# Edge layer of a four-layer GNN kernel: destination rows scattered group by group, node part kept in DRAM over the edge loop and normalised behind it

## The chip, the cores and the metric

One core of a Trainium2 chip runs the whole program in one launch. The metric is the device time of that launch in microseconds; of before there are three timed runs and one profiled execution. The program uses all engines: TensorE (PE), VectorE (DVE), ScalarE (ACT), GpSimd (POOL) and SyncE (SP, which only issues DMAs).

## The reference

A graph of 3125 nodes and 53125 edges, sorted by destination, with 96 features per node, goes through four layers, each `x = x + layer(relu(layernorm(x)))`. The change touches the second one:

```python
def _mlp(h, W, b, gamma, beta):
    h = jax.nn.relu(h @ W + b)
    mu = jnp.mean(h, axis=0)
    var = jnp.mean(jnp.square(h - mu), axis=0)
    return gamma * (h - mu) * jax.lax.rsqrt(var + EPS) + beta
node_feat = _mlp(x, W_node, b_node, g_node, beta_node)
edge_feat = _mlp(edge_attr, W_edge, b_edge, g_edge, beta_edge)
message = jnp.concatenate([x[row], x[col], edge_feat], axis=1)
message = _mlp(message, W_msg, b_msg, g_msg, beta_msg)
agg = jax.ops.segment_sum(message, col, num_segments=node_feat.shape[0])
return agg + node_feat
```

## The kernel before, in words

Nodes lie as B = 25 blocks of P = 125 lanes, taken in NG = 5 groups of G = 5 blocks (a group of one node tensor is 125x480 floats, a whole one 125x2400). The edge layer has a start, a loop over NCH = 85 chunks, and an end.

**Start.** After the layer norm (L671) PE transposes h and makes three products, group by group, into two alternating PSUM buffers (`products`, L1182): Q for the destination side, P for the source side, NF for the node part. VectorE empties each group: Q into H and P into Y by `copy_to` (L816), NF by `relu_to_y` (L785). `prod_psum` counts products made and `prod_used` products emptied; both count through the whole program. Ahead of the first copy VectorE writes ones into the edge inputs (memset, L819, which waits for the lent counts' store `ct_stored`), compares neighbouring destinations (L821, L822, which wait for their load) and computes row indices (L824 to L836), of which `row_of` says where each destination's first and last edge lies. Behind Y's copies it takes Y's largest magnitude (L842), which goes once through PE (L1307), splits Y into two halves of 16 bits (L854, L855), waits for P's store, and batch-normalises NF over all nodes and adds it to X (L790 to L811, L865). SP's queue holds, in this order, the stores of Q (L390) and P (L392), the load of the source indices (L394), the first edge attributes, and the first rows of F (L409); all of an engine's DMAs are issued in program order. POOL, when all of H is there (`pq_ready` 1), scatters its 25 blocks into F at each destination's first edge (L495), gathers the lanes' first Q rows (L501) and then the loop's source rows.

**Loop.** POOL gathers 5 or 4 blocks of source rows of P a chunk, 345 in all (L512), into a ring of four slots; it may begin chunk i when chunk i-3 has been scanned (`s_step`) and squared. The remaining source rows come from PE by one-hot matmuls (L1360, L1361) whose hots VectorE makes (L881). Per chunk VectorE adds (L916, L920), carries Q along runs (L891), adds (L929, which makes z ready) and scans the messages (L905); SP loads F and stores the running sums S. The source steps of `load_src(0)` may not be loaded before `node_part_done`, since NF lies in the same memory; this whole piece of memory, `CT_lent`, belongs to the edge counts, of which 6 of 25 blocks were stored to DRAM at the program's start ("lent").

**End.** VectorE makes 25 tail hots (L947) and copies five groups of tails (L950). POOL, when S is stored, fetches the last row of each destination, 25 blocks (L523). When they have landed, VectorE sums them up, normalises and adds to X (L953 to L971), and layer 3 starts: layer norm, parameter rows (L447, used at L981), products, attention. SP brings the lent counts back (L443) as soon as the loop is through with their memory; the attention's first pass needs them.

```python
            pool.wait_ge(pq_ready, 1)
            sp.wait_ge(node_part_done, 1)
            load_src(0)
```

## Time and profile before

| | us |
|---|---|
| median of three runs | 1804.15 (1803.9 to 1805.33) |
| the profiled execution | 1797.0 |
| its span, first to last instruction | 1795.2 |
| busy in the span: PE, VectorE, POOL, ScalarE | 1352.4, 1294.3, 795.8, 730.6 |

The span is what the trace covers. In its timelines each row begins with the start from the span's begin and the length; a row with xN merges N instructions. Idle time before an instruction stands in brackets with what ended it.

### The profile page before, as it was taken

What the parts mean: (1) busy time and instruction counts of PE and PEld (TensorE: products, weight loads), DVE (VectorE), ACT (ScalarE), POOL (GpSimd) and SP (SyncE); (2) the same over time, 40 slices, a digit from 0 to 9 for tenths busy, and PEclk for the clock granted to TensorE, in tenths of its full rate; (3) what the DMA queues carried; (4) which work ended last, traced back from release to release, by engine and by line L of the source; (5) the groups of instructions that cost most, each with busy time, mean ns of one, the idle gap of its engine ahead of it and who ended that gap; (6) DMA issues with size and microseconds to landing.
All of it is one profiled execution on the core that took longest, in us unless ns stands there. A gap on an engine that the chain in (4) does not pass through costs nothing.

```text
span 1795.2 us, 24710 instructions
## 1 busy us (share of the span) xinstructions
PE 1352.4 (75%) x6711; PEld 846.5 (47%) x6711; DVE 1294.3 (72%) x3751; ACT 730.6 (41%) x1254; POOL 795.8 (44%) x639
## 2 busy tenths in 40 slices
PE   3666667289898956699999999999505578877592
PEld 3333333245554546467776677767404332222351
DVE  8899999532323165879988999898445999996515
ACT  0477777234343420123333333333100579888100
POOL 5132232000000006888888888888530378887000
PEclk9888888689999975699999999999555589899696
DMA  0011111333232003244444444444320000000001
GB/s 22 29 45 44 48 44 35 116 113 110 71 106 70 23 13 82 65 109 123 119 118 118 121 124 120 118 119 124 110 75 5 0 1 1 0 1 1 3 1 27
DMA packets 94347, 115.45 MB, mean 64 GB/s; under 512 B 44685, under 2 KB 86470, under 8 KB 94271
## 3 DMA queue, kind: packets, MB, share of 16 engines
q1 hardware_dynamic: 60926, 84.38, 14.7%
q0 software_dynamic: 33344, 30.15, 7.7%
q8 instruction: 36, 0.59, 0.1%
q14 instruction: 41, 0.33, 0.1%
HBM read 63.71 MB, written 50.29 MB: 64 GB/s over the span
## 4 chain that ended last, share of the span: by engine, by line
DVE 43%; PE 24%; DMA 13%; issue 10%; POOL 5%; ACT 3%; DVEq 1%; SPq 1%; ACTq 0%; POOLq 0%
PE PS L1206 11%; DMA running_sums<-arena 7%; DVE arena L618 6%; DVE PS L1020 4%; DVE arena L619 4%; DVE X L619 4%; DMA arena<-src_part,counts_T 4%; DVE arena L1041 4%; POOL arena L512 3%; DVE arena L905 3%; DVE arena L881 2%; PE PS L1182 2%; PE PS L1244 2%; DVE arena L891 2%; POOL arena L523 2%
## 5 line engine op out<-in xcount | busy, mean ns | idle before, releaser
L512 POOL DMA_INDIRECT arena<-src_part,counts_T x345 | 437.9, 1269 | 105.2 <-issue 73.5
L533 POOL TENSOR_TENSOR arena<-arena 125x500 f32<-125x500 f32 (+1 forms) x175 | 196.2, 1152 | 134.1 <-ACT arena L1574 133.2
L1206 PE MATMUL PS<-counts_T,arena 125*96 125x500 f16 (+1 forms) x1050 | 213.8, 360 | 7.8 <-DVE arena L711 7.8
L1420 PE MATMUL PS<-arena 125*97 125x500 f32 (+1 forms) x350 | 179.0, 617 | 41.3 <-DVE arena L1041 34.8
L495 POOL DMA_INDIRECT dst_part_at_first_edge<-arena,row_of x25 | 34.7, 1387 | 391.5 <-DVEq L838 384.2
L1206 PEld LDWEIGHTS PS<-counts_T,arena 125*96 125x96 f16 x1050 | 118.8, 125 | 105.3 <-issue 32.4
L1549 ACT ACTIVATE arena<-arena 125x480 f32<-125x480 f32 x85 | 51.3, 604 | 266.7 <-DVE arena L929 266.7
L1360 PE MATMUL PS<-arena,counts_T 125*96 125x500 f16 x380 | 150.0, 395 | 12.1 <-DVE arena L881 12.1
L618 DVE TENSOR_SCALAR arena<-arena 125x125 bf16<-125x125 int16 x588 | 156.6, 266 | 2.1 <-PE PS L1139 1.5
L486 POOL DMA_INDIRECT arena<-dst_runs,row_of x50 | 71.9, 1439 | 186.1 <-ACT arena L1483 168.4
L743 DVE TENSOR_TENSOR arena<-PS,arena 125x384 f32<-125x384 f32 (+1 forms) x21 | 10.8, 515 | 192.1 <-PE PS L1217 192.1
L1361 PE MATMUL PS<-arena,counts_T 125*96 125x500 f16 x380 | 146.3, 385 | 0.0
L905 DVE SCALAR_TENSOR_TENSOR arena<-arena 125x96 f32<-125x96 f32 x424 | 133.5, 315 | 4.2 <-issue 3.0
L891 DVE SCALAR_TENSOR_TENSOR arena<-arena 125x96 f32<-125x96 f32 x424 | 133.9, 316 | 0.8 <-issue 0.3
L1333 PEld LDWEIGHTS PS<-W,counts_T 96*125 96x125 f32 x850 | 110.2, 195 | 39.3 <-issue 35.6
L1154 PE MATMUL PS<-arena 125*125 125x500 f16 x296 | 91.3, 454 | 46.8 <-DVE X L619 37.4
L1420 PEld LDWEIGHTS PS<-arena 125*97 125x97 f32 x350 | 52.5, 185 | 154.4 <-DVE arena L1041 136.3
L881 DVE TENSOR_SCALAR arena<-counts_T,node_id 125x500 f16<-125x500 int16 x380 | 123.4, 389 | 2.4
L1574 ACT ACTIVATE arena<-arena 125x500 f32<-125x500 f32 (+1 forms) x175 | 115.1, 659 | 14.7 <-PE PS L1420 14.5
L1041 DVE SCALAR_TENSOR_TENSOR arena<-PS,counts_T 125x500 f32<-125x500 f32 (+1 forms) x175 | 107.5, 618 | 18.6 <-ACT PS L1582 18.2
L1508 ACT ACTIVATE counts_T<-PS 125x500 f16<-125x500 f32 (+1 forms) x157 | 92.1, 586 | 69.5 <-PE PS L1154 69.0
L1154 PE MATMUL PS<-X,arena 125*125 125x500 f16 x292 | 87.6, 449 | 39.0 <-DVE arena L619 38.0
(300 smaller groups left out, 2771.0 us busy)
## 6 DMA issues: line engine op xcount, KB each, us to landing
dst_part_at_first_edge<-zeros SPq DMA_DIRECT2D x120, 166.0 KB
arena<-dst_part_at_first_edge SPq DMA_DIRECT2D x85, 234.4 KB
running_sums<-arena SPq DMA_DIRECT2D x85, 234.4 KB
arena<-src_part,counts_T POOLq DMA_INDIRECT x345, 4.3
counts_T<-src_last_steps SPq DMA_DIRECT2D x21, 244.1 KB
lent_counts<-counts_T SPq DMA_DIRECT2D x1, 4577.6 KB
counts_T<-lent_counts SPq DMA_DIRECT2D x1, 4577.6 KB
arena<-edge_attr_T SPq DMA_DIRECT2D x104, 7.8 KB
```

Source lines behind the costliest of these rows:

```text
L512: pool.indirect_dma_start(out=Z[:, slot, k, :], out_offset=None, in_=P_dram, in_offset=bass.IndirectOffsetOnAxis(ap=src_idx[:, i * G + k:i ...
L533: pool.tensor_tensor(v, v, dst_rows[:, k % 2, 0, 0:nn], ALU.add).then_inc(att_added, 1)
L618: dve.tensor_scalar(onehotL[:, r, :], iota_w[:, 0:P], keyL[:, s:s + 1], None, ALU.is_equal)
L881: dve.tensor_scalar(src_hot[hot_slot(q, b)], src_16, node_id[:, b:b + 1], None, ALU.is_equal).then_inc(src_hots, 1)
L891: dve.scalar_tensor_tensor(QB[:, slot, k, :], prev, same[:, bass.ds(i * G + k, 1)], Dr[:, slot, k, :], ALU.mult, ALU.add).then_inc(q_step, 1)
L905: dve.scalar_tensor_tensor(SO[:, slot, k, :], prev, same[:, bass.ds(i * G + k, 1)], y, ALU.mult, ALU.add).then_inc(s_step, 1)
L1041: dve.scalar_tensor_tensor(att[:, j % SLOTS, 0:nn], EXPS[j % ESLOTS][:, 0:nn], WEIGHT_BOUND, CT[:, i, n0:n0 + nn], ALU.min, ALU.mult).then ...
L1154: pe.matmul(PS[0:P, bass.ds(regs[j], B * W)], onehotL[:, hot(s), :], onehotR[hot(s)], start=False, stop=True, skip_group_check=True).then_ ...
L1206: last = pe.matmul(PS[0:D, 512 * (k % 2):512 * (k % 2) + nn], SPL[:, s, b, :] if isinstance(b, int) else SPL[:, s, bass.ds(b, 1), :].rearr ...
L1360: pe.matmul(gathered, PH[:, 0, b, :], src_hot[hot_slot(q, b)], start=b == 0, stop=False)
L1361: pe.matmul(gathered, PH[:, 1, b, :], src_hot[hot_slot(q, b)], start=False, stop=b == B - 1).then_inc(src_hots_used, 1)
L1420: pe.matmul(PSO[k % 2][:, 0:nn], HS[:, i, :], att[:, j % SLOTS, 0:nn], start=i == 0, stop=i == B - 1).then_inc(att_psum, 1)
```

## The change

It does the following.

- VectorE computes the row indices first, then empties H, and only then does the memset and the comparison.
- POOL scatters each group of H as soon as that group is emptied (`prod_used`), not when all five are.
- NF is emptied by ScalarE, and stored to a new DRAM tensor by SP. PE makes NF's products after the exchange of Y's largest magnitude.
- Behind the loop SP loads NF back, into the same place, ahead of the lent counts; VectorE batch-normalises it behind the tail copies, with PE's sums and ScalarE's root moved along. Only then may the lent counts return.
- `load_src(0)` waits for NF's store instead of for the finished node part. A row that the two batch norms shared is kept apart (`sq_row`).

```diff
+EDGE_PRODUCTS = 2 * NG + 3 * (len(PB) + 1)
+        NF_dram = nc.dram_tensor("node_part", [N, D], fp32).ap()
...
             for c in range(3):
                 load_attr(0, c)
+            sp.wait_ge(prod_used, EDGE_PRODUCTS + 3 * NG + 1)
+            sp.dma_start(NF_dram.rearrange("(b p) c -> p b c", p=P), NF).then_inc(nf_stored, 16)
             load_dst(0, 0)
-            sp.wait_ge(node_part_done, 1)
+            sp.wait_ge(nf_stored, 16)
             load_src(0)
...
             sp.wait_ge(rpart_psum, NCH)
+            sp.dma_start(NF, NF_dram.rearrange("(b p) c -> p b c", p=P)).then_inc(nf_back, 16)
+            sp.wait_ge(node_part_done, 1)
             sp.dma_start(CT_lent, CT_dram).then_inc(ct_back, 16)
...
-            pool.wait_ge(pq_ready, 1)
+            pool.wait_ge(last_idx, 1)
             for k in range(5):
                 pool.wait_ge(d_zero[k], 16 * ZERO_GROUPS)
             for b in range(B):
+                if b % G == 0:
+                    pool.wait_ge(prod_used, EDGE_PRODUCTS + b // G + 1)
                 pool.indirect_dma_start(out=F_dram, out_offset=bass.IndirectOffsetOnAxis(ap=row_of[:, 0, b:b + 1].bitcast(u32), axis=0),
...
-            pool.wait_ge(pq_ready, 3)
+            pool.wait_ge(prod_psum, EDGE_PRODUCTS + 3 * NG + 1)
...
-            dve.wait_ge(ct_stored, 16)
-            dve.memset(ea, 1.0).then_inc(ea_ones, 1)
-            dve.wait_ge(ld_dst, 16)
-            link(dve.tensor_copy(dst_first[:, :], dst_sb[:, 0:1]))
-            dve.tensor_tensor(same[:, 1:T], dst_sb[:, 1:T], dst_sb[:, 0:T - 1], ALU.is_equal).then_inc(q_step, 1)
-
             link(dve.tensor_scalar(lnm[:, :], deg[:, :], 0.5, 1.0e6, ALU.is_lt, ALU.mult))
...
             dve.wait_ge(last_idx, 1)
 
+            products(copy_to(H))
+            dve.engine_nop().then_inc(pq_ready, 1)
+            dve.wait_ge(ct_stored, 16)
+            dve.memset(ea, 1.0).then_inc(ea_ones, 1)
+            dve.wait_ge(ld_dst, 16)
+            link(dve.tensor_copy(dst_first[:, :], dst_sb[:, 0:1]))
+            dve.tensor_tensor(same[:, 1:T], dst_sb[:, 1:T], dst_sb[:, 0:T - 1], ALU.is_equal).then_inc(q_step, 1)
+
             floor_div(lnm[:, :], upto_pos[:, 0, :], T)
...
-            products(copy_to(H))
-            dve.engine_nop().then_inc(pq_ready, 1)
             products(copy_to(Y))
...
-            products(relu_to_y)
-            dve.engine_nop().then_inc(pq_ready, 1)
             dve.wait_ge(prod_psum, n_prod[0] + 1)
...
-            dve.wait_ge(ld_p, 16 * 8)
+            n_prod[0] += NG
             dve.wait_ge(p_stored, 16)
...
-            batch_norm(NF, Y, ROWS[:, 0:1, :], ROWS[:, 1:2, :],
-                       use=lambda bl: link(dve.tensor_tensor(X[:, bl, :], X[:, bl, :], NF[:, bl, :], ALU.add)),
-                       then=squares_summed)
-            dve.engine_nop().then_inc(node_part_done, 1)
+            dve.engine_nop().then_inc(y_free, 1)
...
             products(tails)
+
+            dve.wait_ge(ld_p, 16 * 8)
+            dve.wait_ge(nf_back, 16)
+            batch_norm(NF, Y, ROWS[:, 0:1, :], ROWS[:, 1:2, :],
+                       use=lambda bl: link(dve.tensor_tensor(X[:, bl, :], X[:, bl, :], NF[:, bl, :], ALU.add)))
+            dve.engine_nop().then_inc(node_part_done, 1)
             dve.wait_ge(last_here, 16 * B)
...
-            products(5, D + 1)
             pe.wait_ge(top_ready, 4)
...
             n_prod[0] += 1
+            products(5, D + 1)
...
-            sums_over_lanes(0, 1)
             pe.wait_ge(prod_used, n_prod[0])
...
+            pe.wait_ge(prod_used, n_prod[0])
+            sums_over_lanes(0, 1)
             sums_over_lanes(0)
...
-            n_prod[0] += 3 * NG + 1
-            root(bn_rows[:, 1:2, :])
+            n_prod[0] += 2 * NG + 1
+            act.wait_ge(ct_stored, 16)
+            for g in range(NG):
+                act.wait_ge(prod_psum, n_prod[0] + 1)
+                act.wait_ge(prod_used, n_prod[0])
+                act.activation(NF[:, G * g:G * g + G, :], PO[n_prod[0] % 2][0:P, :, 0:D], ACT.Relu).then_inc(prod_used, 1)
+                n_prod[0] += 1
...
             chunks(act, edge_step)
+            root(bn_rows[:, 1:2, :])
             root(bn_rows[:, 1, :])
```

VectorE ahead of the loop, from the end of the layer norm to H's copies (`arena<-PS`), before:

```order
L671 SCALAR_TENSOR_TENSOR arena<-arena,lnv 125x480 x4
L819 MEMSET counts_T 5x2500 [waits ct_stored]
L821 COPY dst_first<-arena 125x1 [waits ld_dst]
L822 TENSOR_TENSOR arena<-arena 125x424 [waits dve_chain]
L824 TENSOR_SCALAR lnm<-deg 125x25
...
L828 CAST row_of<-lnm 125x25 [waits dve_chain]
...
L836 TENSOR_TENSOR valid<-valid,lnm 125x25 [waits dve_chain]
L816 COPY arena<-PS 125x480 [waits prod_psum,dve_chain]
L816 COPY arena<-PS 125x480 [waits prod_psum] x4
L838 ISA [waits prod_used]
```

and now:

```order
L680 SCALAR_TENSOR_TENSOR arena<-arena,lnv 125x480 x4
L823 TENSOR_SCALAR lnm<-deg 125x25
...
L827 CAST row_of<-lnm 125x25 [waits dve_chain]
L821 COPY arena<-PS 125x480 [waits prod_psum,last_idx]
L821 COPY arena<-PS 125x480 [waits prod_psum] x4
L831 ISA [waits prod_used]
L833 MEMSET counts_T 5x2500 [waits ct_stored]
L835 COPY dst_first<-arena 125x1 [waits ld_dst]
...
L843 TENSOR_TENSOR valid<-valid,lnm 125x25 [waits dve_chain]
L821 COPY arena<-PS 125x480 [waits prod_psum,dve_chain]
```

The memset, the comparison and the second half of the index arithmetic have moved from ahead of H's five copies to between H's and Y's.

POOL at the scatters of H (into `dst_part_at_first_edge`), before:

```order
L495 DMA dst_part_at_first_edge<-arena,row_of 53125x96 [waits d_zero2,d_zero3,d_zero1,d_zero4,d_zero0,pq_ready]
L495 DMA dst_part_at_first_edge<-arena,row_of 53125x96 x24
L501 DMA arena<-dst_part,dst_first 125x96 [waits q_step,q_stored]
L512 DMA arena<-src_part,counts_T 125x96 [waits ld_idx,pq_ready,p_stored]
```

and now:

```order
L504 DMA dst_part_at_first_edge<-arena,row_of 53125x96 [waits d_zero3,d_zero2,d_zero4,d_zero1,prod_used,d_zero0,last_idx]
L504 DMA dst_part_at_first_edge<-arena,row_of 53125x96 x4
L504 DMA dst_part_at_first_edge<-arena,row_of 53125x96 [waits prod_used]
L504 DMA dst_part_at_first_edge<-arena,row_of 53125x96 x4
...
L510 DMA arena<-dst_part,dst_first 125x96 [waits q_step,q_stored]
L521 DMA arena<-src_part,counts_T 125x96 [waits ld_idx,prod_psum,p_stored]
```

The first scatter waits for the indices and the first emptied group, each further five for the next group; the first loop gather waits for the products instead of for the emptied node part.

VectorE behind the loop, from the tail hots to the last rows' arithmetic, before:

```order
L947 TENSOR_SCALAR arena<-arena,lnv 125x125 x24
L950 COPY arena<-PS 125x480 [waits prod_psum] x5
L953 TENSOR_TENSOR arena<-arena,valid 125x2400 [waits last_here,prod_used]
L954 TENSOR_TENSOR arena<-arena 125x2400 [waits dve_chain]
```

and now:

```order
L942 TENSOR_SCALAR arena<-arena,lnv 125x125 x24
L945 COPY arena<-PS 125x480 [waits prod_psum] x5
L797 TENSOR_REDUCE bn_rows<-counts_T 125x96 [waits nf_back,ld_p,prod_used]
L806 TENSOR_SCALAR bn_rows<-PS 125x96 [waits bn_sum]
L807 TENSOR_TENSOR counts_T<-counts_T,bn_rows 125x2400 [waits dve_chain]
L808 TENSOR_TENSOR arena<-counts_T 125x2400 [waits dve_chain]
L797 TENSOR_REDUCE bn_rows<-arena 125x96 [waits dve_chain]
...
L951 TENSOR_TENSOR X<-X,counts_T 125x480 [waits dve_chain]
...
L954 TENSOR_TENSOR arena<-arena,valid 125x2400 [waits last_here]
L955 TENSOR_TENSOR arena<-arena 125x2400 [waits dve_chain]
```

The batch norm of the node part (23 instructions, `bn_rows<-counts_T` to the last `X<-X,counts_T`) stands between the tail copies and the wait for the last rows.

## Rows read from the trace of the kernel before

**Rows 1.** The page: costliest groups, line engine op xcount | busy, mean ns | idle before, releaser

```profile
L512 POOL DMA_INDIRECT arena<-src_part,counts_T x345 | 437.9, 1269 | 105.2 <-issue 73.5
```

**Rows 2.** The waits, 760 to 1267 us: engine line <- releaser: us in total, times, longest

```profile
POOL arena L512 <- issue: 67.4, 221, 0.3
...
DVE arena L920 <- DMA arena<-src_part,counts_T: 42.2, 46, 2.7
```

**Rows 3.** The timeline, POOL, 683 to 762 us: start us, us, instruction, [idle before <-releaser]

```profile
683.21 1.23 POOL L495 DMA_INDIRECT dst_part_at_first_edge<-arena,row_of  x1 [384.19 <-DVEq L838]
...
690.74 1.19 POOL L495 DMA_INDIRECT dst_part_at_first_edge<-arena,row_of  x1 [0.30 <-issue]
...
719.72 2.78 POOL L495 DMA_INDIRECT dst_part_at_first_edge<-arena,row_of  x1 [0.30 <-issue]
722.80 2.39 POOL L495 DMA_INDIRECT dst_part_at_first_edge<-arena,row_of  x1 [0.30 <-issue]
725.50 1.23 POOL L501 DMA_INDIRECT arena<-dst_part,dst_first  x1 [0.30 <-issue]
727.03 1.22 POOL L512 DMA_INDIRECT arena<-src_part,counts_T  x1 [0.31 <-issue]
...
731.60 1.69 POOL L512 DMA_INDIRECT arena<-src_part,counts_T  x1 [0.31 <-issue]
...
760.30 1.21 POOL L512 DMA_INDIRECT arena<-src_part,counts_T  x1 [0.30 <-issue]
```

**Rows 4.** The timeline, VectorE (DVE), 664 to 744 us

```profile
664.82 2.14 DVE L819 MEMSET counts_T<- 5x2500 f32 x1 [0.46 <-issue]
...
674.15 1.22 DVE L816 COPY arena<-PS 125x480 f32<-125x480 f32 x2
...
692.01 0.66 DVE L816 COPY arena<-PS 125x480 f32<-125x480 f32 x1 [1.44 <-PE PS L1182]
...
706.66 2.72 DVE L855 SCALAR_TENSOR_TENSOR counts_T<-arena,p_scales,counts_T 125x2400 f16<-125x2400 f32 x1
...
713.50 4.16 DVE L790 TENSOR_REDUCE bn_rows<-counts_T 125x96 f32<-125x2400 f32 x1 [4.12 <-DMA src_part<-arena]
...
721.47 2.66 DVE L801 TENSOR_TENSOR arena<-counts_T 125x2400 f32<-125x2400 f32 x1
...
743.31 0.66 DVE L929 TENSOR_TENSOR arena<-arena 125x480 f32<-125x480 f32 x1
```

**Rows 5.** The timeline, PE's products before the loop

```profile
668.24 2.42 PE L1182 MATMUL PS<-weights,arena 97*125 97x96 f32 x20 [0.78 <-ACT arena L1449]
...
674.86 28.06 PE L1182 MATMUL PS<-weights,arena 97*125 97x96 f32 x130 [4.20 <-DVE arena L816]
```

**Rows 6.** The timeline, SP's queue before the loop

```profile
682.25 0.27 SPq L390 DMA_DIRECT2D dst_part<-arena  x1
...
695.00 15.44 SPq L394 DMA_DIRECT2D counts_T<-src_runs  x1
```

**Rows 7.** The chain of waits: start us, us, what; two transfers of 125x25x96 floats

```profile
314.23 14.68 DMA X<-x
...
692.75 20.65 DMA src_part<-arena
```

**Rows 8.** Behind the loop: timelines of POOL, VectorE and SP, the chain (1320.82)

```profile
1284.26 1.34 POOL L523 DMA_INDIRECT arena<-running_sums,row_of  x1 [3.90 <-DMA running_sums<-arena]
...
1320.82 5.92 DMA arena<-running_sums,row_of
...
1293.99 0.66 DVE L950 COPY arena<-PS 125x480 f32<-125x480 f32 x1 [1.44 <-PE PS L1374]
...
1366.03 0.25 DVE L981 TENSOR_TENSOR W<-weights,node_row_params 96x96 f32<-96x96 f32 x1
...
1279.56 0.86 SPq L443 DMA_DIRECT2D counts_T<-lent_counts  x1
```

**Rows 9.** The windows, 354 to 360 us: last columns PE's clock, DMA share, GB/s

```profile
354.00:360.00 6.00, 1.46 (x14) 1.29 (x12) 4.92 (x9) 0.00 (x0) 0.00 (x0) 0.99 0.31 127
```

More of the change, by code:

```diff
@@ L174, in build_program @@
         take(P, G * D)
-        msq = same[:, 0:D]
+        sq_row, msq = same[:, 0:D], same[:, 105:105 + D]
         dst_sb = QB[:, :, :, :].rearrange("p s k c -> p (s k c)")[:, 0:T].bitcast(i32)
@@ L260, in build_program @@
         zeros_set = sem("zeros_set")
+        nf_stored, nf_back = sem("nf_stored"), sem("nf_back")
         ct_done, ct_stored, ct_back = sem("ct_done"), sem("ct_stored"), sem("ct_back")
@@ L782, in _ @@
             layer_norm(known=True)
-            def relu_to_y(bl, ps, g):
-                dve.tensor_scalar(NF[:, bl, :], ps, 0.0, None, ALU.max).then_inc(prod_used, 1)
             n_bn = [0]
@@ L792, in sum_nodes, with batch_norm @@
                 dve.wait_ge(bn_sum, n_bn[0])
-            def batch_norm(v, square, gamma, beta, use, then=None):
+            def batch_norm(v, square, gamma, beta, use):
                 mean, scale = bn_rows[:, 0:1, :], bn_rows[:, 1:2, :]
@@ L803, in batch_norm @@
                 dve.tensor_scalar(scale, PS[0:P, 0:D].unsqueeze(1), 1.0 / N, BN_EPS, ALU.mult, ALU.add).then_inc(var_ready, 1)
-                if then:
-                    then()
                 rsqrt(scale)
@@ L958, in _ @@
             dve.wait_ge(sq_read, 1)
-            link(dve.tensor_copy(mean, PS[0:P, 0:D]))
-            link(dve.tensor_scalar(bn_rows[:, :, :], bn_rows[:, :, :], 1.0 / E, None, ALU.mult))
+            link(dve.tensor_scalar(mean, PS[0:P, 0:D], 1.0 / E, None, ALU.mult))
+            link(dve.tensor_scalar(scale, sq_row, 1.0 / E, None, ALU.mult))
             link(dve.tensor_tensor(msq, mean, mean, ALU.mult))
```

5 lines of the change are left out of this document (1 added, 4 removed).

## The prediction

> **What bounds the kernel now.** I read the profile in this order: the costliest groups, the waits inside the edge loop, then engine by engine the stretch before the loop (660 to 765 us) and the stretch behind it (1265 to 1370 us), and the chain of waits for transfers.
>
> The loop's gathers are 345 POOL instructions of 1269 ns with 105.2 us of idle before them [rows 1], 0.30 us each, which is 543 of the 1795.2 us of the span. In the waits of the loop POOL's longest single idle is 0.3 us and most of it has no releaser, while VectorE waits 46 times for a gather to land [rows 2]. So POOL is never held in the loop: the loop ends as early as POOL starts it, and what VectorE, ScalarE or PE save inside it changes nothing. VectorE only has to stay inside the slack of three chunks that the ring of gathered rows gives.
>
> POOL comes to its first gather at 727.03 because it scattered 25 rows of H first, from 683.21 to 725.50, and made one gather in between [rows 3]. It began those when all five groups of H were copied. A scatter takes 1.19 us and 0.30 us of gap; 25 make 37.3 us, and 42.3 were used. 2.8 us of the other 5 are two scatters stretched to 2.78 and 2.39 us [rows 3], while VectorE ran the batch norm's two passes over 125x2400 (one is in [rows 4]). The rest, about 2.2 us, fell on the split that ends at 709.4 [rows 4]. The first gathers show the same stretch: three of 1.65 to 1.69 us, of which one stands in [rows 3], so 1.4 us more.
>
> Behind the loop POOL bounds again. It fetches 25 blocks of last rows from 1284.26, issues the last at 1320.82, and this lands 5.92 us later, at 1326.7 [rows 8]. VectorE has nothing to do from 1294.65, the end of its last tail copy, until then [rows 8]: a hole of 32 us. PE, ScalarE and the DMA queues have larger ones.
>
> **The change, part by part.** Times are places on the trace before.
>
> *Index arithmetic first.* VectorE's layer norm ends at 664.4, where the memset's 0.46 us of idle begins [rows 4]. Before, the memset (2.14 us) and the wait for the destinations came next, and the first copy of H started at 674.15. PE had two groups ready since 670.7: it made 20 pieces in 2.42 us from 668.24, then stood 4.20 us [rows 5]. Now only five small operations (0.2 us each by their spacing, 1.1 us) stand ahead, done by 665.5, so PE is the later one: group 0 is ready at 669.45, its copy of 0.67 us ends at 670.2. POOL starts about 1.0 us after its release: the end of H's last copy released SP's store of Q at 682.25 [rows 6] and the first scatter at 683.21. **First scatter 671.2 instead of 683.21: 12.0 us earlier.** Later groups never hold POOL: even at the low clock, 28.06 us for 130 pieces or 2.16 us a group [rows 5], a group is made in less than the 7.5 us in which POOL scatters one. Bounds: 671.0 to 672.1, the latter if PE's first group already runs at the low clock. (130 pieces in 28.06 us are 0.216 us each at a granted clock of 1.2 GHz, 20 in 2.42 are 0.121 at 2.4 GHz.)
>
> *Scatters and first gathers beside other VectorE work.* The batch norm leaves this stretch: its 2.8 us on scatters and 1.4 us on gathers go. The split stays beside scatters (2.2 us); the memset and a comparison are new there, for which I put 0.5 us (bounds 0 and 1.5). Scatters end at 671.2 + 37.3 + 2.2 + 0.5 = 711.2, and the gather of the first Q rows takes 1.53. **First gather of the loop 712.7 instead of 727.03: 14.3 earlier; with the 1.4 us, 15.7.**
>
> *What must be there by 712.7.* Q's store was issued at 682.25 [rows 6] and P's landed at 713.40, 20.65 us after its issue [rows 7]; the two (125 x 25 x 96 floats each, 2.4 MB together) moved back to back in 31.2 us, beside scatters. H is now copied by about 676, 6 us earlier (bounds 674.6 and 679.4), and Y at about 688.5 instead of 692.7: the memset, the comparison and eight small operations (4.6 us) now stand between the two, then two copies of groups that are ready and three at 2.1 us. That is still before Q's store is through, so P lands near 707.5. The load of the source indices sat in SP's queue 15.44 us, until 710.44, 3 us before P landed [rows 6]; so it lands about 3 us behind P, at 710.5. POOL is 2 us later than that: hidden, but this is the thinnest cover. With H at 679.4, P lands at 710.6 and the indices at 713.6, and 1 us is lost. The last product group used to end at 702.9 [rows 5]; PE starts no later now, loses a few us of stall in other places and has one exchange more before NF's groups: 703 to 706, under cover.
>
> *Node part to DRAM.* ScalarE, which has nothing else there, makes the five passes that cost VectorE about 0.67 us each, one per product group of 2.1 us: nothing. The store (1.2 MB) goes behind P and the indices in SP's queue: 14.68 us as the load of X, 20.65 as the store of P [rows 7], so it lands at 725 to 731. The first rows of F (0.24 MB, 3 us) and the first source steps queue behind it. VectorE, which loses 27.8 us of batch norm (713.50 to 741.3), would start chunk 0 at about 729 instead of 741.3 and have its z at 731.5 instead of 743.97 [rows 4]; chunk 1 follows near 739. POOL needs chunk 1 scanned at its 21st gather: 760.30 before [rows 3], 744.5 now. That leaves 5 us; with the slow store 0 to 1.
>
> *Behind the loop.* The store's return takes the place in SP's queue that the lent counts had, 1279.56 [rows 8]: lands at 1294.2 to 1300.2 by the same two rows. VectorE is free at 1294.65, the batch norm takes 27.8, so X is done between 1322.5 and 1328, in the hole. But it now runs beside the 25 fetches of last rows, and by the stretch that it caused in front (2.8 + 1.4) these end 4.2 us later: last rows at 1330.9. **Cost 4.2 us**; bounds 0 (its passes fall otherwise between POOL's reads) and 6, and as much as 1.5 us may come back because the lent counts no longer share the queues with the fetches. The lent counts (125 x 6 x 3125 halves, 4.69 MB) start at 1322.5 to 1328; at the 127 GB/s of the same tensor's store [rows 9] they need 37 us: 1360 to 1365. The parameter rows of the next layer are behind them in the queue and are needed at 1366.03 [rows 8], then 1370; the counts themselves 25 us later. Nothing. The two sums over lanes and the square root move into the same hole.
>
> **Sum:** -12.0 (start) - 2.8 + 0.5 (scatters) - 1.4 (first gathers) + 4.2 (fetches of last rows) = -11.5 us. The profiled execution took 1797.0 us, so 1785.5; the median of the three runs is 7.2 us above it, and the same 11.5 off 1804.15 gives **1792.6 us**.
>
> *A rule against this.* The row shows 1.59 us of stretch on a scatter beside a 2.66 us pass [rows 3, 4]. The Trainium skill, page "SBUF — State Buffer", section "Who interferes with whom", says that a VectorE instruction with two inputs in SBUF contends with a GpSimd instruction that reads SBUF, and that the second one blocks fully until the first ends. By that, POOL could lose the whole length of the passes rather than a part, which rival 2 prices from rows. The trace so far bears out the contention but not the full block.
>
> **The rivals.**
> 1. *The loads hold POOL.* P, the indices or the first chunks come too late, since NF's store fills SP's queue. For: 2 us and 5 us of cover only, and one issue sat 15.44 us [rows 6]. Against: NF is issued behind both loads. POOL would start at 716 to 719: gain 5 to 8 us, time 1796 to 1799.
> 2. *Passes block POOL whole.* The batch norm has two passes of 2.66 and fifteen of 0.67 us with both inputs in SBUF, 15.4 us. If each holds a fetch, the tail costs 15.4 instead of 4.2: -11.5 + 11.2, no change, 1804. Against: in front the same passes beside the same engine cost 4.2.
> 3. *Slower: the return of NF is late.* From 1303 on each us of delay ends the batch norm after the last rows (1330.9), and VectorE, PE and the attention wait. To eat 11.5 us it must land after 1314.6, 35 us after its issue, where the rows say 15 to 21; rows of 384 bytes and the fetches share the queues, so it can't be excluded. Landing at 1321 would make it 1811. The lent counts would then be late by the same step, not more.
> 4. *It does not do what it says:* something else holds the first scatter (the zeros of F, or an index transfer), so POOL starts as before. Then only VectorE's 27.8 us fall, which POOL does not need: 4.2 paid behind, 4.2 got in front: 1804.
>
> **How the numbers follow.** My forecast 0.74; rival 1 0.13; rival 2 0.03; rival 3 0.05; rival 4 0.05. About 0.2%, 3.6 us, is what can be told from no change here. The forecast's own bounds are -17 (-15.7, without the 0.5 and the first 0.2 of the start, and with some 0.6 back from the queues, the tail costing nothing) to -6.8 (start 0.9 later, memset 1.0 more, indices 1.0 late, 6 on the tail): 1787 to 1797.5. Rival 1 reaches 1799. Range 1787 to 1799. Faster takes the forecast and nearly all of rival 1: 0.86; same, rivals 2 and 4 and a corner of rival 1: 0.09; slower, rival 3: 0.05.
>
> **What would show it.** In the new profile: first scatter near 671, first loop gather at 712 to 714, loop gathers still without idle above 0.3 us; the wait for the returned node part ends at 1279 to 1285 (all moved by 15.7 from its place today); fetches of last rows stretched by about 4 us in total; VectorE again idle before the last rows land. Wrong if POOL idles before or in the loop for a transfer, or if the batch norm's end is what the last rows' arithmetic waits for.

## The result, and the profile after

| | us |
|---|---|
| after, median of five runs | 1784.01 (1780.93 to 1790.19) |
| before, median of the five runs beside them | 1803.9 (1799.26 to 1805.33) |
| ratio | 0.9902, interval 0.9883 to 0.9921 |
| profiled execution of after, and its span | 1780.93, 1779.1 |

The forecast was 1792.6, with a range from 1787 to 1799. The sign was right, and the time fell 3 us below the range: 19.9 us less by the medians, 16.1 us less by the two spans (1795.2 and 1779.1), where 11.5 were forecast. Two later sets of after gave ratios of 0.9907 and 0.9925; their medians lie 16.7 and 11.5 us below those of before beside them. The mean of the three ratios is 0.991, 16 us. So two things have to be told apart: about 4.5 us that steps of the sum missed, and what the executions scatter.

The costliest groups of after (columns as in [rows 1]):

```profile
L521 POOL DMA_INDIRECT arena<-src_part,counts_T x345 | 433.3, 1256 | 105.1 <-issue 76.8
...
L504 POOL DMA_INDIRECT dst_part_at_first_edge<-arena,row_of x25 | 31.9, 1276 | 383.2 <-DVE arena L821 375.9
```

The 345 gathers have the same idle time before them as in [rows 1], 105 us, and take 4.6 us less. The waits of the loop, 744 to 1250 us (as in [rows 2]):

```profile
ACT arena L1556 <- DVE arena L924: 241.9, 78, 6.7
POOL arena L521 <- issue: 71.0, 233, 0.3
...
DVE arena L915 <- DMA arena<-src_part,counts_T: 42.3, 45, 2.2
```

POOL's longest idle in the loop is still 0.3 us, and VectorE still waits 45 times for a gather. POOL sets the loop, as before. Its timeline:

```profile
672.80 1.23 POOL L504 DMA_INDIRECT dst_part_at_first_edge<-arena,row_of  x1 [375.92 <-DVE arena L821]
...
695.33 1.98 POOL L504 DMA_INDIRECT dst_part_at_first_edge<-arena,row_of  x1 [0.30 <-issue]
697.62 2.45 POOL L504 DMA_INDIRECT dst_part_at_first_edge<-arena,row_of  x1 [0.30 <-issue]
...
712.32 1.23 POOL L510 DMA_INDIRECT arena<-dst_part,dst_first  x1 [0.30 <-issue]
713.86 1.22 POOL L521 DMA_INDIRECT arena<-src_part,counts_T  x1 [0.30 <-issue]
...
744.31 1.21 POOL L521 DMA_INDIRECT arena<-src_part,counts_T  x1 [0.30 <-ACT arena L1559]
...
1267.29 1.31 POOL L532 DMA_INDIRECT arena<-running_sums,row_of  x1 [4.32 <-DMA running_sums<-arena]
...
1287.17 1.21 POOL L532 DMA_INDIRECT arena<-running_sums,row_of  x1 [0.30 <-issue]
1288.68 2.26 POOL L532 DMA_INDIRECT arena<-running_sums,row_of  x1 [0.30 <-issue]
1291.25 2.39 POOL L532 DMA_INDIRECT arena<-running_sums,row_of  x1 [0.30 <-issue]
...
1301.51 1.65 POOL L532 DMA_INDIRECT arena<-running_sums,row_of  x1 [0.30 <-issue]
...
1304.98 1.65 POOL L532 DMA_INDIRECT arena<-running_sums,row_of  x1 [0.30 <-issue]
1306.93 1.21 POOL L532 DMA_INDIRECT arena<-running_sums,row_of  x1 [0.30 <-issue]
```

What released the first scatter is now the first copy of H. The two stretched scatters of [rows 3], at 719.72 and 722.80, are gone; the two beside VectorE's split, 1.98 and 2.45 here, are still there. The 21st gather, 744.31, starts with 0.30 us of idle, as the first does. Behind the loop four fetches of 25 are stretched, and the first two by 0.1 us. The last pieces of the chain of waits there:

```profile
1306.93 3.15 DMA arena<-running_sums,row_of
1310.11 2.67 DVE arena L954
```

In [rows 8] the same last fetch took 5.92 us to land. VectorE's timeline at the same place shows the returned node part and the end of its batch norm:

```profile
1281.83 4.16 DVE L797 TENSOR_REDUCE bn_rows<-counts_T 125x96 f32<-125x2400 f32 x1 [4.57 <-DMA counts_T<-node_part]
...
1287.17 2.69 DVE L807 TENSOR_TENSOR counts_T<-counts_T,bn_rows 125x2400 f32<-125x2400 f32 x1
1289.90 2.66 DVE L808 TENSOR_TENSOR arena<-counts_T 125x2400 f32<-125x2400 f32 x1
...
1301.42 0.66 DVE L815 TENSOR_TENSOR counts_T<-counts_T,bn_rows 125x480 f32<-125x480 f32 x1
...
1309.04 0.66 DVE L951 TENSOR_TENSOR X<-X,counts_T 125x480 f32<-125x480 f32 x1
1310.11 2.66 DVE L954 TENSOR_TENSOR arena<-arena,valid 125x2400 f32<-125x2400 f32 x1 [0.40 <-DMA arena<-running_sums,row_of]
```

VectorE first waited 4.57 us for the node part; then the batch norm ended at 1309.70, and the last rows landed 0.4 us later. The hole of 32 us was filled to the brim. SP's queue:

```profile
676.11 0.27 SPq L393 DMA_DIRECT2D dst_part<-arena  x1
689.89 0.26 SPq L395 DMA_DIRECT2D src_part<-arena  x1
690.19 14.10 SPq L397 DMA_DIRECT2D counts_T<-src_runs  x1
...
705.42 0.29 SPq L438 DMA_DIRECT2D node_part<-counts_T  x1
717.07 4.77 SPq L410 DMA_DIRECT2D arena<-dst_runs  x1
...
1262.17 0.27 SPq L448 DMA_DIRECT2D counts_T<-node_part  x1
1309.79 0.86 SPq L450 DMA_DIRECT2D counts_T<-lent_counts  x1
```

H's last copy was through by 676.1, and the source indices were issued by 704.3, 9.6 us before the first gather. The node part's return was issued at 1262.17 and landed by 1281.8, after 19.6 us.

**Places behind one origin.** Executions shift as a whole before the edge layer (the last row of its layer norm, L671 or L680, starts anywhere from 661.4 to 665.8), so here all times are us behind the start of that row. "Landed" is when the arithmetic on the last rows starts, and the column before it is the time from the last fetch's start to that.

| profile | first scatter | first gather | loop, first to last gather | 25 fetches | landing | landed | rest to the end | span |
|---|---|---|---|---|---|---|---|---|
| before | 21.79 | 65.61 | 540.46 | 36.56 | 6.01 | 665.41 | 468.4 | 1795.2 |
| after | 9.76 | 50.82 | 536.96 | 39.64 | 3.18 | 647.07 | 469.0 | 1779.1 |
| after, second set | 9.75 | 50.81 | 539.64 | 39.65 | 3.15 | 648.52 | 470.7 | 1781.6 |
| after, third set | 9.75 | 51.67 | 541.65 | 39.66 | 3.14 | 651.60 | 471.7 | 1788.6 |

In the first profile of after the last rows' arithmetic comes 18.3 us earlier than in before and the span is only 16.1 us shorter: its layer norm's row starts 1.6 us later (663.04 against 661.42), and the rest is 0.6 us longer.

The places in front and behind the loop hold to within 1 us from one profile of after to the next. The loop's length and the rest don't: each differs by 3 to 5 us between executions of one and the same kernel. A profile is one execution: after's first was the fastest of its five, after's third the slowest of its six (1790.37), and the second of a_alone below the slowest of its five (1794.07).

The loop's part of this scatter has a place. From the first to the last gather POOL's idle time is 104.9 us in before and 104.8, 104.9 and 104.9 in the three profiles of after; what differs is the time in the gathers themselves: 435.6 against 432.1, 434.8 and 436.8. At 1.21 us each the 344 would take 416, so 16 to 21 us of the loop is what gathers were stretched by; 41 to 50 gathers in each of these profiles took more than 1.3 us.

### The profile page after: what moved, and what is told of

It is laid out like the page before. It is cut to its first block, busy times and chain, and to the rows that moved or that the text cites. A ratio compares the mean times of both kernels' runs of the same rounds, so it can differ in the third digit from the quotient of the medians.

```text
span 1779.1 us, 24717 instructions
## 1 busy us (share of the span) xinstructions
PE 1348.2 (76%) x6711; PEld 844.6 (47%) x6711; DVE 1289.3 (72%) x3746; ACT 733.7 (41%) x1259; POOL 791.0 (44%) x639
## 3 DMA queue, kind: packets, MB, share of 16 engines
q1 hardware_dynamic: 67186, 86.78, 15.4%
## 4 chain that ended last, share of the span: by engine, by line
DVE 40%; PE 24%; DMA 12%; issue 11%; POOL 7%; ACT 3%; DVEq 1%; SPq 1%; POOLq 0%; ACTq 0%
PE PS L1207 12%; DVE arena L627 6%; DMA arena<-src_part,counts_T 6%; DMA running_sums<-arena 5%; POOL arena L521 4%; DVE arena L628 4%; DVE X L628 4%; DVE PS L1021 4%; DVE arena L1042 3%; DVE arena L900 3%; DVE arena L876 2%; PE PS L1245 2%; POOL arena L532 2%; DVE arena L886 2%; PE PS L1183 2%
## 5 line engine op out<-in xcount | busy, mean ns | idle before, releaser
L521 POOL DMA_INDIRECT arena<-src_part,counts_T x345 | 433.3, 1256 | 105.1 <-issue 76.8
L1155 PE MATMUL PS<-arena 125*125 125x500 f16 x296 | 87.1, 437 | 49.9 <-DVE X L628 40.7
L1582 ACT ACTIVATE arena<-arena 125x500 f32<-125x500 f32 (+1 forms) x175 | 115.0, 658 | 14.0 <-PE PS L1422 13.8
L1324 PE MATMUL PS<-counts_T,eW 5*96 5x125 f32 x850 | 116.6, 281 | 5.1 <-DMA counts_T<-edge_attr_T 5.1
```

Source lines behind the costliest of these rows:

```text
L521: pool.indirect_dma_start(out=Z[:, slot, k, :], out_offset=None, in_=P_dram, in_offset=bass.IndirectOffsetOnAxis(ap=src_idx[:, i * G + k:i ...
```

## The experiments

Each was timed beside before on its chip; where nothing else is said, a kernel is after or before with the edit that is shown. Ratios are to before.

**The two halves.** `a_alone` is after without the node part's way to DRAM: the batch norm is back in front of the loop and the lent counts return as before, ahead of the fetches. `b_alone` is before with that way, and with before's order of index arithmetic and scatters. The core of the edit, as `a_alone` undoes it in after:

```diff
-            sp.dma_start(NF_dram.rearrange("(b p) c -> p b c", p=P), NF).then_inc(nf_stored, 16)
...
-            sp.wait_ge(nf_stored, 16)
+            sp.wait_ge(node_part_done, 1)
...
-            sp.dma_start(NF, NF_dram.rearrange("(b p) c -> p b c", p=P)).then_inc(nf_back, 16)
-            sp.wait_ge(node_part_done, 1)
...
-            n_prod[0] += NG
+            batch_norm(NF, Y, ROWS[:, 0:1, :], ROWS[:, 1:2, :],
```

> The front half alone: indices first, H scattered group by group; the node part and its batch norm stay ahead of the loop as before. Theory (POOL's start sets the loop): counted from the layer norm before the scatters, the first scatter comes 12.0 us earlier, POOL is not held anywhere, the batch norm's stretch (about 4 us) still falls on POOL ahead of the loop, and the last rows' fetch is as before: 12 us faster than before in all, about 0.9934 of its time. Rival (VectorE sets the loop's begin): the batch norm still ends at about 735 us, POOL is then held at its 21st gather, idle times over 0.3 us appear before a gather of the loop, and the gain is 6 us or less.

> The other half alone: node part through ScalarE to DRAM and its batch norm behind the loop, but VectorE's order and POOL's wait for all of H as before. Theory (POOL's start): the first scatter is where it was before; only the stretch goes, 3 to 7 us ahead of and early in the loop, and the tail costs 0 to 1 us: 3 to 6 us faster than before, ratio 0.997 to 0.998. Rival (VectorE's 27.8 us of batch norm were on the path): 12 us or more faster, ratio 0.993 or less.

Measured: a_alone 1790.42, ratio 0.995 (0.9932 to 0.9968); b_alone 1798.64, ratio 1.0002 (0.9989 to 1.0015), before 1799.2. Both were run once more in a later set, for the scatter:

> The front half alone, again. From the layer norm to the arithmetic on the last rows it was 13.2 us shorter than before, the whole runs 9 us (interval 6 to 12). Theory (the marks are right and the rest is the scatter of runs): marks within 1.5 us of the first time, whole runs 9 to 13 us faster than before. Rival (something behind the marks gives 4 us back): again 9 us or less, with the part behind the last rows 2 to 4 us longer than in the changed kernel.

> The other half alone, again. Its marks were 4.2 us shorter than before, its whole runs equal (interval -2 to +3 us). Theory (the two halves add up): marks again 3 to 5 us shorter, whole runs 1 to 5 us faster. Rival (it is worth nothing alone): ratio 1.000 within 0.001 again.

Measured: a_alone 1782.04, ratio 0.9909 (0.9887 to 0.993); b_alone 1797.22, ratio 0.9989 (0.9976 to 1.0003).

| profile | first scatter | first gather | loop | 25 fetches | landing | landed | span |
|---|---|---|---|---|---|---|---|
| a_alone | 9.76 | 51.30 | 543.43 | 36.45 | 6.10 | 652.17 | 1786.0 |
| a_alone, again | 9.75 | 51.29 | 545.61 | 36.65 | 5.78 | 655.86 | 1792.3 |
| b_alone | 21.77 | 62.79 | 539.49 | 39.73 | 3.56 | 661.18 | 1793.3 |
| b_alone, again | 22.32 | 63.34 | 539.83 | 39.64 | 3.10 | 661.65 | 1798.1 |

What follows. The early first scatter belongs to the first half alone (9.76 and 9.75 against 21.77 and 22.32), which brings the last rows 13.2 and 9.6 us forward. The second half lengthens the fetches by 3.1 to 3.2 us and shortens the landing by 2.5 to 2.9; it brings them 4.2 and 3.8 us forward. The means, 11.4 and 4.0, add up to 15.4, against 16.3 for the mean of after's three profiles: the halves add, to within what the loops scatter. By whole runs the second half is worth 0 to 2 us, which its two intervals don't separate from nothing, so the 3 to 6 us that were expected of it are not shown, while the first half gave 8.8 us in one set and 16.6 in the other with the same program. The second of these is larger than what its own profile, the slowest of the five executions, shows at the last rows (9.6), so much of it is scatter. In that set a_alone was even faster than after (1787.2, below), so its whole runs show no gain of the second half on top of the first. That the halves add rests on the places of two profiles each, and not on the whole runs.

**The lent counts out of the fetches' way.** Before, with one wait more: the counts return only when the last rows are there.

```diff
             sp.wait_ge(rpart_psum, NCH)
+            sp.wait_ge(last_here, 16 * B)
             sp.dma_start(CT_lent, CT_dram).then_inc(ct_back, 16)
```

> The kernel before with one wait more: the lent counts are loaded back when the last rows have landed, no longer beside their fetches. Theory (the counts' transfer delays the landing of the last fetch): the last fetch lands about 3.2 us after its issue instead of 5.9, the arithmetic on the last rows starts 2.8 us earlier; the counts and the parameter rows behind them come late by 0 to 3 us, so the whole is 0 to 3 us faster. Rival (the landing time is the backlog of POOL's own queue): still 5 to 6 us, and the time the same or up to 3 us longer.

Measured: 1797.27, ratio 0.9985 (0.9971 to 0.9999). Its chain of waits:

```profile
1321.36 3.12 DMA arena<-running_sums,row_of
```

The last fetch lands after 3.12 us instead of 5.92. A single wait, with no batch norm moved, gives the whole gain in landing that after shows. The whole run gets 1.9 us shorter by the medians and 2.7 by the ratio, at the edge of what can be told. The late counts have a small price. VectorE's timeline of this kernel:

```profile
1366.21 0.26 DVE L982 TENSOR_TENSOR W<-weights,node_row_params 96x96 f32<-96x96 f32 x1 [2.35 <-DMA node_row_params<-bias_rows]
```

The parameter rows are now behind 4.69 MB in the queue and VectorE waits 2.35 us for them (2.04 in after). PE's first product in after was released by ScalarE's copy, not by this, so the wait is covered there.

**The batch norm behind the last rows.** After, with the batch norm held back until the last rows are there:

```diff
             dve.wait_ge(ld_p, 16 * 8)
             dve.wait_ge(nf_back, 16)
+            dve.wait_ge(last_here, 16 * B)
             batch_norm(NF, Y, ROWS[:, 0:1, :], ROWS[:, 1:2, :],
```

> The changed kernel, with the batch norm of the node part held until the last rows have landed. Theory: the fetches are no longer stretched (36.6 us from first to last instead of 39.6), and the 27.8 us of the batch norm stand open, so it is 24.7 us slower than the changed kernel, about 5 us slower than before. Rival (the stretch is chance, not the batch norm): the fetches still take 39 to 40 us. Rival (something else ends last there): less than 20 us slower than the changed kernel.

Measured: 1810.66, ratio 1.0048 (1.0029 to 1.0067), 26.6 us more than after in the same set. POOL's 25 fetches take 36.53 us from first to last and the last 23 of them 1.21 or 1.22 us each; with the batch norm beside them they take 39.64. So the batch norm costs POOL 3.1 us, and putting it in the hole saves 27.8 us of VectorE on the path. The arithmetic on the last rows starts at +673.1, where it was +648.5 in after of the same set: 24.6 us later, and 24.7 were expected. The whole runs lost 2 us more than that, which the places don't explain. The two rows of VectorE that matter, the wait for the last rows and the arithmetic on them:

```profile
1310.44 4.16 DVE L797 TENSOR_REDUCE bn_rows<-counts_T 125x96 f32<-125x2400 f32 x1 [29.83 <-DMA arena<-running_sums,row_of]
...
1338.24 2.65 DVE L955 TENSOR_TENSOR arena<-arena,valid 125x2400 f32<-125x2400 f32 x1
```

1338.24 less 1310.44 is 27.8 us, the length that the prediction gave the batch norm.

**After again.** The same program in two later sets.

> The changed kernel itself once more, beside the two that vary it. Theory: ratio to before 0.990, as in the first measurement; first scatter 8.1 us after the last row of the layer norm begins its group, loop gathers 537 us from first to last with no idle over 0.31 us, 39.6 us from first to last fetch of last rows. If the 2 us that the loop took less than forecast are chance, this profile's loop is 537 to 541 us; if they belong to the change it is within 1 us of 537.

> The changed kernel on the same chip as its two halves and the version with the early first group: 0.989 to 0.992 of before; marks to the arithmetic on the last rows 17 to 18.3 us shorter than before, the sum of its halves within 1.5 us.

Measured: 1784.01, ratio 0.9907 (0.9887 to 0.9926), and 1787.2, ratio 0.9925 (0.9904 to 0.9947). The 17 runs of after in the three sets lie from 1780.9 to 1791.3. The loop took 539.63 us in the second set, inside the 537 to 541 that were expected if the first profile's short loop is chance. In the third set the last rows came 13.8 us earlier than in before, where 17 to 18.3 were expected: a loop 4.7 us longer than the first profile's and a first gather 0.85 us later make the difference.

**An earlier start still.** `q_interleaved` has PE make each group of Q right behind that group's transposes. `first_group` does so for the first group only, behind the second's transposes, and moves the load of the source indices ahead of Q's store; of its edit only the moved load is shown. The core of each:

```diff
-            transposes(grouped=True)
-            products(7, D + 1)
+            for g in range(NG + 1):
...
+                        last = pe.transpose(PT[n_t[0] % 2][0:D, k, 0:P], H[:, g * G + k, :], ident[:, :])
...
+                        last = pe.matmul(PO[n_prod[0] % 2][0:P, k, 0:D], TB[0:D + 1, n0:n0 + P], WT[0:D + 1, 7, :],
```

```diff
+            sp.wait_ge(ct_stored, 16)
+            sp.dma_start(src_idx, src_runs).then_inc(ld_idx, 16)
...
-            sp.dma_start(src_idx, src_runs).then_inc(ld_idx, 16)
```

> The changed kernel, in which PE makes each group's product for Q one group behind its transposes instead of behind all five, so that POOL's first scatter can start earlier. Theory (POOL's start sets the loop, and the loads of P and of the source indices have 3 to 4 us of cover left): the first scatter 3 us earlier relative to the layer norm, all later marks of POOL with it, 3 us faster than the changed kernel, 0.9883 to 0.989 of before. Rival (the loads hold POOL, since they are what POOL needs next): the first loop gather stays within 1 us of where it is, and POOL shows idle time over 0.3 us before it.

Measured: 1788.33, ratio 0.9904 (0.9875 to 0.9933), in six runs from 1775.22 to 1790.39: no gain over after (1784.01 in the same set) is shown. The first scatter comes 2.4 us earlier, at +7.39, and POOL loses that again. Its timeline:

```profile
709.77 1.23 POOL L510 DMA_INDIRECT arena<-dst_part,dst_first  x1 [0.31 <-issue]
714.26 1.22 POOL L521 DMA_INDIRECT arena<-src_part,counts_T  x1 [3.27 <-DMA counts_T<-src_runs]
```

and its SP queue:

```profile
693.30 0.26 SPq L395 DMA_DIRECT2D src_part<-arena  x1
693.61 14.43 SPq L397 DMA_DIRECT2D counts_T<-src_runs  x1
```

In this order the last copy of H came later: behind the layer norm's last row, Q's and P's stores went out 4.7 and 3.8 us later than in after, and the indices behind them held POOL for 3.27 us. The first gather comes at +51.65, where after's came between 50.8 and 51.7. This is rival 1 in its own shape: it exists. In after it was about 3 us away, by an estimate from these rows (the indices went out 3.8 us later and POOL was 2.1 us earlier, and 3.0 us of the wait are more than a plain gap).

> The changed kernel, in which PE makes only Q's first group early, between the second and third transposes, and SP loads the source indices ahead of Q's store. Theory (POOL's start, with the indices' load as the next bound, which held POOL 3 us in the interleaved kernel): first scatter about 2.9 us earlier relative to the layer norm (6.9 instead of 9.8), first loop gather at 48 instead of 50.8 with no idle before it, so 2 to 3 us faster than the changed kernel. Rival (P's store is the next bound too): idle over 0.3 us before the first loop gather, released by the store of P, and less than 1 us gained.

> The version with Q's first group early, again, for the size of its gain. Theory: first loop gather again 48.5 us behind the layer norm's last row's begin (the changed kernel 50.8 to 51.7), the marks to the arithmetic on the last rows 2 to 3 us shorter than the mean of the changed kernel's, ratio to before 0.988 to 0.991. Rival (nothing is gained in whole): ratio 0.991 or more.

Measured: 1784.09, ratio 0.9914 (0.9896 to 0.9931), and 1782.11, ratio 0.9901 (0.9882 to 0.9921). First scatters at +7.15 and +7.16, first gathers at +48.57 and +48.60 with no wait for the indices, last rows landed at +646.25 and +647.72: mean 647.0, where after has 649.1. The first gather is 2.2 to 3.1 us earlier each time. By whole runs, 12 of this kernel have a mean of 1783.2 and 17 of after 1785.3, and in the one set that both share it is 3.1 us ahead by the medians with intervals that overlap (0.9914 and 0.9925). It may be 2 us better than after; the runs don't settle that.

**A longer store.** After, with the node part stored a second time, to another tensor, and the source steps waiting for both:

```diff
             sp.dma_start(NF_dram.rearrange("(b p) c -> p b c", p=P), NF).then_inc(nf_stored, 16)
+            sp.dma_start(NF_twice.rearrange("(b p) c -> p b c", p=P), NF).then_inc(nf_stored, 16)
             load_dst(0, 0)
-            sp.wait_ge(nf_stored, 16)
+            sp.wait_ge(nf_stored, 32)
```

> The changed kernel with the node part stored twice ahead of the loop (1.2 MB more in SP's queue, between the store and the first rows of F). It measures the cover of rival 1. Theory (VectorE has 8 us of slack at POOL's 21st gather, and nothing more): the first rows of F and the first source steps land 15 to 18 us later, chunk 1 is scanned near 753 instead of 737 us, so POOL stands idle once, 7 to 11 us, before the 21st gather and not after it, and the kernel is 7 to 11 us slower than the changed one, 0.995 to 0.998 of before. Rival (the queue's length doesn't matter to POOL): no idle over 0.3 us, time as the changed kernel. Rival (each chunk is late): idle before many gathers and over 15 us slower.

Measured: 1788.87, ratio 0.9942 (0.992 to 0.9963). SP's queue and then POOL's timeline of this kernel:

```profile
703.89 0.30 SPq L439 DMA_DIRECT2D node_part<-counts_T  x1
704.23 15.80 SPq L440 DMA_DIRECT2D node_part_twice<-counts_T  x1
720.13 14.53 SPq L411 DMA_DIRECT2D arena<-dst_runs  x1
734.71 0.49 SPq L413 DMA_DIRECT2D arena<-dst_part_at_first_edge  x1
```

```profile
741.95 1.21 POOL L523 DMA_INDIRECT arena<-src_part,counts_T  x1 [0.30 <-issue]
748.83 2.17 POOL L523 DMA_INDIRECT arena<-src_part,counts_T  x1 [5.68 <-DVE arena L902]
```

Behind the layer norm's last row (661.55 here, 663.04 in after) the first rows of F were issued 14.3 us later than in after (734.71, 721.88), and the messages of chunk 1 were ready 13.8 us later (748.46, 736.18). POOL stands 5.68 us, 5.4 more than a plain gap, at the 21st gather, the one that the prediction named; no other gather of the loop has more than the plain gap before it. So of some 14 us of delay about 8.5 were cover, where the prediction had 5 and, with the slow store, 0 to 1. By whole runs the ratio is 0.003 above the mean of after's three, 5 to 6 us, which fits the 5.4; 7 to 11 were expected of both.

## Why the prediction was wrong, point by point

Its mechanism was right for the start, the scatters and the covers. The sum was too small, mainly by one term, the landing; the stretch that VectorE's passes cause was read wrongly; and the range was too narrow for the executions.

- **Start: right.** Forecast: first scatter 12.0 us earlier. Behind the layer norm it came at +9.76 instead of +21.79: 12.0, in all three profiles of after and both of a_alone.
- **Scatters and first gather: right.** Forecast 14.3 earlier. Measured 14.8, 14.8 and 13.9, mean 14.5. The copies of groups never held a scatter, and the split's two stretched scatters stayed, as the prediction left them.
- **Cover of the indices and of chunk 1: right.** In after no gather waited. With the edit of q_interleaved the first cover is used up, with store_twice the second. ScalarE's five copies took 0.57 us each and held nobody.
- **Loop: within its scatter.** Forecast 1.4 shorter; measured 3.5 shorter, 0.8 shorter and 1.2 longer than before's one profile, mean 1.0 shorter. That can't be told from 1.4; the a_alone profiles, 3.0 and 5.2 longer, show how far it wanders. The prediction also held that what VectorE saves inside the loop changes nothing, since POOL is never idle for it. The rows speak against that: the gathers take 16 to 25 us more than 1.21 us each, at the same idle time, and of the 663 that take more than 1.3 us in the fourteen profiles 661 end 1.05 to 1.14 us behind the end of an instruction of VectorE (see rival 2). No run took such passes out of the loop, so the gain is not shown.
- **Fetches: the size was off by 1.** "Cost 4.2 us" was 3.1, the same in all three profiles. The price was carried over from the batch norm beside scatters and gathers in front, where the passes over 125x2400 stretched two scatters by 1.59 and 1.20 us and those over 125x480 three gathers. Behind the loop two of the batch norm's passes over 125x2400 stretched two fetches by 1.05 and 1.18 us, and fifteen over 125x480 stretched two, by 0.44 each. The difference is where in a pass a transfer happened to start.
- **The step that failed: the landing.** The prediction said that "as much as 1.5 us may come back because the lent counts no longer share the queues with the fetches", put 0 into the sum and 0.6 into the bounds. It was 2.85 us, and before_counts_late shows it alone: 3.12 instead of 5.92. The row that would have priced it was there, [rows 8]: 5.92 us for one fetch of 125 rows of 384 bytes, beside 4.69 MB in flight. So was a transfer of the same size without that neighbour, the one at 725.50 in [rows 3]. Before's DMA view gives its time to landing, 3.1 us, and the two together give 2.8 us for the term:

```profile
arena<-dst_part,dst_first POOLq DMA_INDIRECT x1, 3.1
```

In after the same gather started 6.9 us behind the issue of the node part's store (712.32 and 705.42) and took 5.7 us to land.
- **The sum at the last rows.** By the means of after's three profiles: -14.5 to the first gather, -1.0 for the loop, -1.0 from the last gather to the first fetch (15.7 instead of 16.8), +3.1 for the fetches and -2.85 for the landing make -16.3. The third of these was in no term; it was 14.9 and 16.5 us in the two profiles of a_alone, so it is within the scatter of one program. Before stands here with a single profile, so its loop's scatter is in every difference.
- **Behind the last rows nothing was gained.** The rest took 468.4 us in before and 469.0, 470.7 and 471.7 in after. One piece of the first profile's rest is TensorE's clock. In the windows of PE's products for layer 3 (columns as in [rows 9]) before had

```profile
1369.50:1373.40 3.90, 3.89 (x36) 3.90 (x36) 0.80 (x3) 0.00 (x0) 0.00 (x0) 1.00 0.00 0
1373.50:1386.00 12.50, 12.50 (x62) 12.50 (x62) 2.40 (x9) 0.00 (x0) 0.00 (x0) 0.50 0.01 1
```

and after has

```profile
1352.90:1354.20 1.30, 1.25 (x12) 1.25 (x12) 0.00 (x0) 0.00 (x0) 0.00 (x0) 1.00 0.00 0
1354.30:1369.00 14.70, 14.70 (x72) 14.70 (x72) 2.67 (x12) 0.00 (x0) 0.00 (x0) 0.50 0.00 1
```

PE entered the same products at 2.4 GHz (1.00) both times and fell to 1.2 (0.50) after nine groups of four before, after three now. A group starts each 0.44 us at the one level and each 0.84 at the other, so six groups cost 2.4 us: the first product was 16.6 us earlier, VectorE's last copy of these products only 14.0. The end of the span is 16.1 us earlier, so about 2 us of this came back later, and no run shows where. For the rests of 470.7 and 471.7 no cause is shown either.

- **The range.** It was made from the bounds of the terms and left out that one program's executions spread by 10 us (after: 1780.9 to 1791.3) and that the three runs of before, 1804.15, lay above its later medians, 1798.7 to 1800.8. The mean ratio, 0.991, of 1804.15 is 1788.1, which the range holds; the measured set's 1784.0 it does not. The earlier landing and the smaller stretch together, 2.85 + 1.1, take the forecast from 1792.6 to 1788.6. From there to the 1784.0 of the measured set the places show another 0.9 us; the rest is no larger than what medians of one program differ by (after: 1784.01 to 1787.2, before: 1798.7 to 1803.9), and no step is shown for it. That the third set's 11.5 us equal the forecast is chance.

**The rivals.** Rival 1 did not happen, and both of its covers are real. Rival 2 is refuted as it was priced: seventeen passes of together 15.4 us cost POOL 3.1. But the rule behind it stands. The fetches at 1288.68, 1291.25 and 1301.51 each start inside a pass of VectorE with both inputs in SBUF, and each ends 1.08 us after that pass does: 1290.94 after 1289.86, 1293.64 after 1292.56, 1303.16 after 1302.08. So a fetch loses what is left of the pass when it starts, and not the pass's whole length. The fetch at 1287.17, which starts together with a pass, and those beside the reduction at 1281.83 take 1.21 us. Before's scatters do the same. The pass that the prediction didn't show is

```profile
718.78 2.66 DVE L800 TENSOR_TENSOR counts_T<-counts_T,bn_rows 125x2400 f32<-125x2400 f32 x1
```

The scatter that starts inside it at 719.72 ends at 722.50, 1.06 us after the pass (721.44), and the one at 722.80 ends at 725.19, 1.06 us after the next (724.13). In the fourteen profiles, from the scatters to the last fetch, 417 indirect transfers start well inside such a pass over 480 or 2400 elements a lane (0.06 us or more behind its start, 0.13 or more ahead of its end); all 417 are stretched, and 405 of them end 1.06 to 1.13 us after the pass (the other twelve later). None of the 333 that start inside such a reduction or inside an addition with an input in PSUM takes more than 1.24 us. With norm_late's edit, which moves the passes away from the fetches, the four stretched fetches are gone. The Trainium skill's page "SBUF — State Buffer", section "Who interferes with whom", has the second instruction blocked fully until the first ends; this trace agrees. The prediction's "the contention but not the full block" misread its rows: it held the stretch of 1.59 us against the whole 2.66 us of a pass, where only 1.72 us of it were left.

Rival 3 did not happen: the return took 19.6 to 19.7 us in all profiles that have it, inside the forecast's 15 to 21. But the batch norm ended 0.4 us ahead of the last rows, where 3 to 8 were forecast, since those rows were also early; any later return is now paid in full. Rival 4 is refuted by the first scatter.

## What to carry to other kernels

When one engine issues the bounding sequence (here 1.21 us and a gap of 0.30 for each indirect transfer), find what stands between its release and its first instruction, release it by the first piece instead of the whole, and then look which covers behind it are the thinnest: here about 3 and 8 us, and two small edits used them up. Large transfers that nobody needs yet should start behind the small ones that are waited for: one wait took 2.8 us off the landing of the last fetch. To price a VectorE pass beside such transfers, ask which of them start inside it and what is left of it then, and not how long it is. And a range needs the spread of executions, taken from several runs of one program, beside the bounds of its terms: three runs that lie within 1.5 us did not show a spread of 10.

## What the runs showed of the hardware

- The last indirect fetch (125 rows of 384 bytes) landed 5.8 to 6.1 us behind its start in the three profiles where the lent counts' return (4.69 MB) had been started before the last fetches (before, a_alone twice), and 3.1 to 3.6 us in the eleven profiles where it had not.
- The return of the node part, 1.2 MB in rows of 384 bytes, took 19.6 to 19.7 us beside the fetches in nine profiles, where rows of before gave 14.68 and 20.65 for two tensors of that size [rows 7].
- An issue on SP can itself take as long as a large transfer ahead of it: 14.10 us for the source indices in after, 15.80 for the second store in store_twice and 14.53 for the load behind it.
- The fetches that the batch norm stretched were the same in every profile of after, to 0.01 us (2.26, 2.39, 1.65, 1.65): two passes of 2.7 us cost about 1.1 each, and of fifteen passes of 0.66 us only two cost anything. A transfer of 1.21 us on POOL that starts inside a VectorE pass with both inputs in SBUF ends 1.06 to 1.13 us after the pass, in 405 of 417 cases, and later in the other twelve; 333 that start inside reductions over 2400 elements a lane or additions with an input in PSUM take at most 1.24 us.
- The 345 gathers of the loop have 104.9 us of idle time before them in thirteen of the profiles, to 0.1 us (110.2 in store_twice), and the loop still differs by 8.7 us between them: the sum of the stretched gathers differs.
- TensorE fell to 1.2 GHz after 1.3 us of layer 3's products in one profile and after 3.9 us in another, of nearly the same program.
